# A fused decoder layer on one core: router work in groups of batches, full-height bias rows, bfloat16 maxima, turned context, written-out turns

## The chip, the cores and the metric

One core of a Trainium2 chip runs the whole program in one launch. The metric is the device time of that launch in microseconds (us). TensorE is called PE here, VectorE DVE, ScalarE ACT, GpSimd POOL and SyncE SP.

## The reference

For 32 batches of 128 tokens with 256 features the layer adds three terms in turn to x:

```
x = x + selfattention(layernorm(x))            # 16 heads of 16, weights fake-quantized to 8 bits, biases
x = x + crossattention(layernorm(x), context)  # rotary angles on q and k, no biases
x = x + experts(layernorm(x))                  # router over 8 experts, top 2, capacity 1024 rows
logits = xf @ Wr + br; topv, topi = top_k(logits, 2); gates = softmax(topv)
rank = cumsum(sel, axis=0) - sel; keep = (sel > 0) & (rank < cap)
h = gelu(xg @ W1 + b1); out = h @ W2 + b2       # per expert, on the rows that it keeps
```

A token's place in an expert is the number of earlier tokens, over all batches, that chose it.

## The kernel before, in words

The program has two blocks. `attention` (to about 770 us) makes both attentions and the router, batch by batch, and scatters each normalized row with its gates into a table in DRAM, once per chosen expert; `experts` then goes through eight experts of 1024 rows. The change lies in `attention`.

Three chains of stages run per batch: **a** (self-attention), **c** (cross-attention), **r** (router). Each engine has one list that is walked once per turn; an entry such as `c2.turn_x` means chain c, batch t - 2, stage `turn_x`. These lists (`PE_ORDER`, `ACT_ORDER`, `DVE_ORDER`, `POOL_ORDER`) fix the order on every engine; semaphores do the rest. `turns` writes out turns 0 to 4 and the last four, and puts turns 5 to 31 in a loop whose waits are computed from a register.

Inside a or c: DVE takes mean and variance (`norm_stats`, `norm_aggr`), POOL the reciprocal root (`ln_pool`), DVE applies them (`ln_dve_apply`, L278). PE turns the rows (`turn_x`, L291; for c also the context, L294), ACT and DVE split them into a high and a low part (L457, L536), PE projects q and k with three matmuls per block (`linear`, L303), and on chain a adds the bias by one matmul of a two-row weight of ones with a two-row bias, high and low part (L307, L411). c's q and k are rotated by DVE (L548 to L551) and POOL (`rotate`, L701), halved by ACT and DVE for float16 (L471, L560, L561) and turned by PE (`turn_q`, `turn_k`). PE makes the scores by rows only for the row maxima (`rows_a`, `rows_b`), DVE reduces them (`row_max`, L570) and splits them into a high and a low bfloat16 (`max_high`, `max_low`), PE turns these (`turn_max`), then makes the scores by columns and adds the negative maxima in PSUM through `sel_head` (`columns_a`, `columns_b`). ACT takes the exponentials, PE weighs v (`weigh`) and turns back, DVE divides, PE projects out, DVE adds to x (`residual`).

The router (`r`): PE turns and multiplies the normalized rows (`turn`, `logits`), DVE takes the best two (`top`, `which`), compares indices (`one_hot`), counts (`chosen`), ACT an exponential (`gate`), DVE the gates. PE ranks the 128 tokens by a triangular matmul plus one with `selsum`, the count over earlier batches, which POOL keeps (`count`). DVE turns ranks into slots (`ranks` to `place`), and POOL issues two indirect DMAs (`scatter`, L716). There is one buffer `r_xn`, so the rows of the next batch wait for the scatter of this one (`norm_apply`).

## Time and profile before

| | us |
|---|---|
| median of 3 runs | 1187.38 (1185.44 to 1188.23) |
| profiled execution, its own time | 1189.93 |
| its span, first to last instruction | 1188.2 |
| attention up to the first instruction of the experts (DVE, POOL, ACT) | 769.9 |
| PE, DVE, ACT, POOL busy | 1033.8, 826.4, 546.5, 407.9 |

A matmul's busy time overlaps the next one's; where the pace matters, distances between starts are read. Busy time is the mean over two different blocks, so the rows below are read by stretch.

### The profile page before, as it was taken

The numbers are of one execution on the slowest core, as the hardware profiler recorded it, in microseconds if no ns is written. First come the engines' busy times: TensorE is split into PE (matmuls) and PEld (weight loads), VectorE is DVE, ScalarE is ACT, GpSimd is POOL, SyncE is SP. The second block draws the span as 40 slices with busy tenths as digits, with TensorE's granted clock in tenths as the row PEclk, the third lists the DMA queues.
The fourth block names the chain that finished last, engine by engine and source line by source line (L and its number), as shares of the span: only waits on it lengthen the run. The fifth ranks groups of instructions, "written<-read, shape, count | busy, mean of one in ns | idle before, by whom it ended". The sixth has DMA issues, their size and how long they took to land. (4 is left out here: it accounts for less than half of the span.)

```text
span 1188.2 us, 29537 instructions
## 1 busy us (share of the span) xinstructions
PE 1033.8 (87%) x10817; PEld 844.8 (71%) x10817; DVE 826.4 (70%) x2478; ACT 546.5 (46%) x891; POOL 407.9 (34%) x537
## 2 busy tenths in 40 slices
...
DMA packets 48880, 65.24 MB, mean 55 GB/s; under 512 B 4466, under 2 KB 43703, under 8 KB 47696
## 3 DMA queue, kind: packets, MB, share of 16 engines
...
## 5 line engine op out<-in xcount | busy, mean ns | idle before, releaser
L1003 PE MATMUL o_bank<-w_hi,g_hi 128*128 128x256 f32 x512 | 151.9, 297 | 11.6 <-DVE g_lo L1111 11.6
L1031 ACT ACTIVATE act_out<-h_bank,b_now 128x512 f32<-128x512 f32 x128 | 87.1, 688 | 151.8 <-PE h_bank L986 135.1
L1003 PE MATMUL o_bank<-w_lo,g_hi 128*128 128x256 f32 x512 | 147.7, 288 | 0.0
L1003 PE MATMUL o_bank<-w_hi,g_lo 128*128 128x256 f32 x512 | 147.6, 288 | 0.0
L1109 DVE CAST g_hi<-act_out 128x512 fp32r<-128x512 f32 x128 | 87.0, 680 | 49.4 <-ACT act_out L1031 49.2
L1072 POOL TENSOR_TENSOR w_lo<-w_raw,w_hi 128x2048 fp32r<-128x2048 f32 x15 | 69.1, 4607 | 147.6 <-ACT w_hi L1044 79.5
L701 POOL TENSOR_TENSOR rot<-rope 128x512 f32<-128x512 f32 x32 | 41.0, 1280 | 211.2 <-DVE rope L551 211.2
L1003 PEld LDWEIGHTS o_bank<-w_hi,g_hi 128*128 128x128 f32 x512 | 100.2, 196 | 16.8 <-DVE g_lo L1111 16.7
L1134 DVE TENSOR_TENSOR y<-o_bank,b_t 128x256 f32<-128x256 f32 x64 | 27.2, 425 | 121.2 <-PE o_bank L1003 120.9
L1083 POOL DMA_INDIRECT out<-yw,token x64 | 104.4, 1631 | 16.4 <-issue 16.2
L489 ACT ACTIVATE a_p<-a_banks 128x1024 f32<-128x1024 f32 x64 | 62.1, 1024 | 96.2 <-PE a_banks L354 96.2
L986 PE MATMUL h_bank<-xT_hi,w_hi 128*128 128x512 f32 x256 | 101.5, 397 | 2.6 <-issue 2.6
L986 PE MATMUL h_bank<-xT_lo,w_hi 128*128 128x512 f32 x256 | 101.4, 396 | 0.0
L986 PE MATMUL h_bank<-xT_hi,w_lo 128*128 128x512 f32 x256 | 101.4, 396 | 0.0
L1003 PEld LDWEIGHTS o_bank<-w_lo,g_hi 128*128 128x128 f32 x512 | 100.1, 196 | 0.0
L1003 PEld LDWEIGHTS o_bank<-w_hi,g_lo 128*128 128x128 f32 x512 | 100.1, 196 | 0.0
L570 DVE TENSOR_REDUCE c_nmax<-c_banks 128x8 f32<-128x1024 f32 x64 | 78.4, 1225 | 29.3 <-PE c_banks L347 29.3
L1111 DVE TENSOR_TENSOR g_lo<-act_out,g_hi 128x512 fp32r<-128x512 f32 x128 | 88.6, 692 | 4.4
L273 POOL TENSOR_TENSOR c_var<-c_mv,eps 128x1 f32<-128x1 f32 x32 | 6.1, 189 | 227.1 <-DVE c_mv L269 227.1
L716 POOL DMA_INDIRECT expert_rows<-r_xn,r_sidx x64 | 69.9, 1093 | 27.5 <-issue 27.5
L570 DVE TENSOR_REDUCE a_nmax<-a_banks 128x8 f32<-128x1024 f32 x64 | 77.8, 1217 | 0.9 <-PE a_banks L347 0.8
L303 PE MATMUL c_banks<-c_w_hi,c_xT_hi 128*128 128x256 f32 x192 | 60.2, 314 | 13.5 <-DVE c_xT_lo L536 13.5
...
## 6 DMA issues: line engine op xcount, KB each, us to landing
...
expert_rows<-r_xn,r_sidx POOLq DMA_INDIRECT x64, 2.5
...
```

Of the source, the lines that this page charges most:

```text
L303: m = e.matmul(dst, l, w[:, j, i0:i0 + n, :].rearrange("p a d -> p (a d)"), start=k == 0, stop=(not bias and k == 3 * KT - 1))
L489: e.activation(t["p32"][:, half].rearrange("p o i q -> p (o i q)"), pair[s][half], ACT.Exp).then_inc(v[f"p_{tag}"], 1)
L570: ch.mark(e.tensor_reduce(t["nmax"][:, half * HALF:(half + 1) * HALF], pair[s][half].rearrange("p (i k) -> p i k", k=P), AX.X, ALU.max, ne ...
L701: e.tensor_tensor(rot[:].rearrange("p n d -> p (n d)"), rope[0][:].rearrange("p n d -> p (n d)"), rope[1][:].rearrange("p n d -> p (n d)") ...
L716: e.indirect_dma_start(xg, bass.IndirectOffsetOnAxis(R["sidx"][:, k:k + 1], 0), R["xn"][:], None, bounds_check=SLOTS - 1, oob_is_err=False ...
L986: mm = pe.matmul(h_bank[m % 4][:], w[:, j, m * P:(m + 1) * P], r[:, j, :], start=k == 0, stop=k == 3 * KT - 1)
L1003: mm = pe.matmul(o_bank[r % 2][:, 0:DIM], l[:, m, r * P:(r + 1) * P], w[:, m, :], start=k == 0, stop=k == 3 * MT - 1)
L1031: a.activation(act_out[m % 2][:], h_bank[m % 4][:], ACT.Gelu, bias=b1_now[:, m:m + 1]).then_inc(gelu_s, 1)
L1072: p.tensor_tensor(lo[:].rearrange("p j n -> p (j n)"), raw[:].rearrange("p j n -> p (j n)"), hi[:].bitcast(F32).rearrange("p j n -> p (j n ...
L1083: p.indirect_dma_start(out, bass.IndirectOffsetOnAxis(token[h][:, r:r + 1], 0), yw[h][:, r, :], None, bounds_check=TOKENS + CAP - 1, oob_i ...
L1109: d.tensor_copy(g_hi[h][:, m, :], act_out[m % 2][:]).then_inc(g_hi_s, 1)
L1111: d.tensor_tensor(g_lo[h][:, m, :], act_out[m % 2][:], g_hi[h][:, m, :].bitcast(F32), ALU.subtract).then_inc(g_lo_s, 1)
```

## The change

- The router's work behind `which` is done for groups of 8, 8, 8, 4, 2, 1 and 1 batches, in the turn of a group's last batch. `rank` ranks a whole group: one triangular matmul, one for each earlier batch in it, one for each earlier group (`total`). POOL makes the gates (`gap`, `gates`). Batch i of a group is scattered i turns after its end; the rows wait in a ring of 24.
- `bias2` and the weight of ones have 128 rows, all but two of the bias zero.
- The row maxima are written as bfloat16 at once; `max_high` and `max_low` go, `sel_head` halves.
- The context lies in DRAM already turned. PE's context turns go; ACT takes its high part (`split_ctx`), POOL its low part, and c's `split_x` on both engines shrinks to x.
- All turns are written out, and the four orders are others.

```diff
+GROUPS = (8, 8, 8, 4, 2, 1, 1)
+RING = 24
+GROUP_END = [sum(GROUPS[:g + 1]) - 1 for g in range(len(GROUPS))]
+GROUP_OF = [g for g, m in enumerate(GROUPS) for _ in range(m)]
...
 PE_ORDER = order_of("""
-    a1.columns_b r4.rank c2.project_v a0.turn_x c3.turn_o a1.weigh c3.project_out c2.turn_q a1.turn_back
-    c2.turn_k a0.project_qk r3.turn c2.rows_b a1.turn_o r3.logits a0.project_v c2.rows_a a1.project_out
-    a0.turn_q c2.turn_max c2.columns_a a0.turn_k c2.columns_b a0.rows_b a0.rows_a c1.turn_x c2.weigh
-    c1.project_qk a0.turn_max c2.turn_back a0.columns_a
+    a1.turn_x c3.turn_q c3.turn_k a2.turn_back a1.project_qk r4.turn c3.rows_b a2.turn_o r4.logits
+    a1.project_v c3.rows_a a2.project_out a1.turn_q c3.turn_max a1.turn_k c3.columns_a c3.columns_b a1.rows_b
+    c2.turn_x a1.rows_a c3.weigh a1.turn_max c2.project_qk a1.columns_b a1.columns_a c3.turn_back c2.project_v
+    r4.rank c3.turn_o a1.weigh c3.project_out
 """)
 ACT_ORDER = order_of("""
-    a0.split_x c2.split_v a1.take_o c2.turned_q r3.turned a0.split_qk a1.turned_o a0.split_v a0.turned_q
-    c2.exp_a c2.exp_b c1.split_x r3.gate c2.take_o a0.exp_a a0.exp_b c1.split_qk c2.turned_o
+    a1.exp_a c3.turned_o c2.split_qk c1.split_ctx r4.gate a1.take_o a0.split_x c2.turned_q c2.split_v
+    r3.turned a0.split_qk a1.turned_o a0.split_v a0.turned_q c2.exp_a c2.exp_b c1.split_x c2.take_o a0.exp_b
 """)
 DVE_ORDER = order_of("""
-    a0.norm_stats c4.residual a0.norm_aggr r4.norm_stats r4.norm_aggr a2.invert a0.norm_apply c3.turned_k
-    r4.norm_apply a2.normalize c3.max_b r4.logits a1.split_qk c3.max_a c3.max_high c3.max_low r4.top
-    c3.turned_max a2.residual c2.norm_stats c2.norm_aggr a1.turned_k c2.norm_apply r4.which r4.which_float
-    a1.max_b c2.split_x r4.one_hot a1.max_a a1.max_high r4.gate_sum a1.max_low r4.chosen r4.gate_first
-    a1.turned_max c2.rotate r4.gate_second c3.invert r4.ranks c3.normalize r4.rank_of r4.limit r4.place
-    c2.split_qk a0.split_x
+    r5.norm_aggr c4.turned_k r5.norm_apply a3.invert a3.normalize a1.norm_apply r6.rank_of c4.max_b r5.logits
+    a2.split_qk c4.max_a a3.residual c4.turned_max c3.norm_stats r5.top c3.norm_aggr a2.turned_k c3.norm_apply
+    a2.max_b a2.max_a c3.split_x r5.which r5.which_float r6.limit a2.turned_max r5.one_hot r6.place
+    a0.norm_stats r5.chosen r5.total c3.rotate c4.invert c4.normalize r5.ranks a0.norm_aggr c3.split_qk
+    c4.residual r4.norm_stats a1.split_x
 """)
 POOL_ORDER = order_of("""
-    a0.norm r4.norm c2.norm c2.rotate r4.count r4.scatter
+    c5.rotate r7.gap r7.gates c4.split_ctx a2.norm r6.norm c4.norm r7.scatter
 """)
 MAX_LAG = max(lag for order in (PE_ORDER, ACT_ORDER, DVE_ORDER, POOL_ORDER) for _, lag, _ in order)
 
...
+GROUPED = ("gap", "gate", "gates", "which_float", "one_hot", "chosen", "total", "rank", "ranks", "rank_of", "limit", "place")
+def instances(stage, b):
+    if stage in GROUPED:
+        return [g for g, end in enumerate(GROUP_END) if end == b]
+    if stage == "scatter":
+        return [i for i in range(BATCH) if GROUP_END[GROUP_OF[i]] + (i - GROUP_END[GROUP_OF[i]] - 1 + GROUPS[GROUP_OF[i]]) == b]
+    return [b] if 0 <= b < BATCH else []
 
...
-                    for j in range(KT):
-                        m = e.transpose(bk[2][:, DIM + j * P:DIM + (j + 1) * P], ctx_now[:, j * P:(j + 1) * P], ident[:])
                 m.then_inc(v["xT_ps"], 1)
...
-                    m = e.matmul(dst, ones2[:], bias2[:, i0:i0 + n, :].rearrange("p a d -> p (a d)"),
+                    m = e.matmul(dst, ones_r[:], bias2[:, i0:i0 + n, :].rearrange("p a d -> p (a d)"),
...
+                if s == "c":
+                    after(e, v["ctx_lo"], b)
...
+            def rank(g):
...
+                first, m = GROUP_END[g] + 1 - GROUPS[g], GROUPS[g]
+                ranks = room[:, DIM + EXPERTS:DIM + EXPERTS + m * EXPERTS].rearrange("p (b e) -> p b e", e=EXPERTS)
+                e.matmul(ranks, before[:], R["sel"][:, first:first + m, :], start=True, stop=False, skip_group_check=True)
+                for i in range(m - 1):
+                    e.matmul(ranks[:, i + 1:, :], onesb[:], R["sel"][:, first + i:first + i + 1, :].broadcast_to([P, m - 1 - i, EXPERTS]),
+                             start=False, stop=False, skip_group_check=True)
+                for i in range(g + 1):
+                    mm = e.matmul(ranks, onesb[:], R["total"][:, i:i + 1, :].broadcast_to([P, m, EXPERTS]), start=False,
+                                  stop=i == g, skip_group_check=True)
+                mm.then_inc(rv["rank_ps"], 1)
...
+            def split_ctx():
+                e.wait_ge(s_ctx, 16 * b + 16)
+                reuse(e, v["v_ps"], b)
+                e.activation(t["xT_hi"][:, 1].rearrange("p j q -> p (j q)"), ctx_now[:], ACT.Copy).then_inc(v["ctx_hi"], 1)
...
+                with nc.allow_low_precision("the shift of a softmax, the same in all its terms"):
+                    m = e.tensor_reduce(t["nm"][:, :, half * HALF // 2:(half + 1) * HALF // 2],
+                                        pair[s][half].rearrange("p (o i k) -> p o i k", o=2, k=P), AX.X, ALU.max, negate=True)
+                m.then_inc(v["nm"], 1)
 
...
             def norm_apply():
-                if not (isinstance(b, int) and b == 0):
-                    e.wait_ge(s_scat, b * 16 * TOPK)
-                ln_dve_apply(e, R, rv, b)
+                if b >= RING:
+                    e.wait_ge(s_scat[GROUP_OF[b - RING]], 16 * TOPK * GROUPS[GROUP_OF[b - RING]])
...
+                e.max_index(R["idx"][:, b, :], R["top"][:, b, :], R["logits"][:, b % 2, :]).then_inc(rv["which"], 1)
+            def which_float(g):
+                e.wait_ge(rv["which"], GROUP_END[g] + 1)
...
+            def total(g):
+                with nc.allow_low_precision("counts of at most sixteen"):
+                    m = e.tensor_reduce(R["total"][:, g + 1, :], R["sel"][:, of(g), :].rearrange("p b e -> p e b"), AX.X, ALU.add)
...
+            def ranks(g):
...
+                rank = bank["c"][1][:, DIM + EXPERTS:DIM + EXPERTS + m * EXPERTS].rearrange("p (b e) -> p b e", e=EXPERTS)
+                e.tensor_tensor(R["prod"][:, 0:GROUPS[g]], rank.unsqueeze(2).broadcast_to([P, m, TOPK, EXPERTS]), R["oh"][:, of(g)],
+                                ALU.mult).then_inc(rv["rank_read"], 1)
...
+            def split_ctx():
+                after(e, v["ctx_hi"], b)
+                e.tensor_tensor(t["xT_lo"][:, 1].rearrange("p j q -> p (j q)"), ctx_now[:],
+                                t["xT_hi"][:, 1].bitcast(F32).rearrange("p j q -> p (j q)"),
+                                ALU.subtract).then_inc(v["ctx_lo"], 1)
...
+            def gap(g):
+                e.wait_ge(rv["which"], GROUP_END[g] + 1)
+                ch.carry()
+                e.tensor_copy(R["xn"][:, row_of(g), FIRST], R["idx"][:, of(g), 0])
+                ch.mark(e.tensor_copy(R["xn"][:, row_of(g), TOKEN], token_of[:, of(g)]))
+                e.tensor_tensor(R["d"][:, of(g)], R["top"][:, of(g), 1], R["top"][:, of(g), 0], ALU.subtract).then_inc(rv["gap"], 1)
+
+            def gates(g):
+                after(e, rv["gap_exp"], g)
+                ch.link(e.tensor_tensor(R["s"][:, of(g)], R["e"][:, of(g)], one[:, 0:1].broadcast_to([P, GROUPS[g]]), ALU.add))
+                ch.link(e.tensor_tensor(R["g"][:, 0, of(g)], R["s"][:, of(g)], minus_one[:, 0:1].broadcast_to([P, GROUPS[g]]), ALU.pow))
+                ch.link(e.tensor_tensor(R["xn"][:, row_of(g), GATE], R["e"][:, of(g)], R["g"][:, 0, of(g)], ALU.mult))
+                ch.mark(e.tensor_tensor(R["xn"][:, row_of(g), GAP], R["g"][:, 0, of(g)], R["xn"][:, row_of(g), GATE], ALU.subtract))
+
...
             def scatter():
-                after(e, rv["sidx"], b)
+                after(e, rv["sidx"], GROUP_OF[b])
+                ch.wait()
...
+                    e.indirect_dma_start(xg, bass.IndirectOffsetOnAxis(R["sidx"][:, b, k:k + 1], 0), R["xn"][:, b % RING, :], None,
+                                         bounds_check=SLOTS - 1, oob_is_err=False).then_inc(s_scat[GROUP_OF[b]], 16)
...
+            for t in range(BATCH + MAX_LAG):
...
+                for s, lag, stage in order:
+                    for b in instances(stage, t - lag):
+                        if stage in GROUPED:
+                            route(eng, *args, None)[stage](b)
+                        else:
+                            (route if s == "r" else layer)(eng, *args, *(() if s == "r" else (s,)), b)[stage]()
...
-                sp.wait_ge(ev["c"]["xT_ps"], b)
-                sp.dma_start(ctx_now[:], ctx[bass.ds(b, 1)].rearrange("b s d -> (b s) d")).then_inc(s_ctx, 16)
+                sp.wait_ge(ev["c"]["ctx_lo"], b)
+                sp.dma_start(ctx_now[:], ctx[bass.ds(b, 1)].rearrange("b c q -> (b c) q")).then_inc(s_ctx, 16)
...
-            for off in (0, HDIM, P // 2, P // 2 + HDIM):
+            for off in (0, P // 2):
-                                        pattern=[[-1, HEADS], [0, P]], channel_multiplier=1))
+                                        pattern=[[-1, HALF], [0, P]], channel_multiplier=1))
-            e.memset(ones2[:].bitcast(F32), 1.0)
+            e.memset(ones_r[:].bitcast(F32), 1.0)
...
+            e.memset(bias2[:].bitcast(F32), 0.0)
...
+    return np.ascontiguousarray(ctx.transpose(0, 2, 1).reshape(BATCH, KT, P, SEQ).transpose(0, 2, 1, 3).reshape(BATCH, P, KT * SEQ))
```

POOL before, turn 4, the last one that is written out ahead of the loop (a loop turn has the same operations): the norms of a, r and c, the rotation `rot`, the count, an operation on a spare tile that carries the wait for the slots `r_sidx`, and the two scatter DMAs.

```order
L273 TENSOR_TENSOR a_var<-a_mv,eps 128x1 [waits a_ln_stats]
L274 TENSOR_TENSOR a_rstd<-a_var,minus_half 128x1 [waits pool_chain]
L273 TENSOR_TENSOR r_var<-r_mv,eps 128x1 [waits r_ln_stats]
L274 TENSOR_TENSOR r_rstd<-r_var,minus_half 128x1 [waits pool_chain]
L273 TENSOR_TENSOR c_var<-c_mv,eps 128x1 [waits c_ln_stats]
L274 TENSOR_TENSOR c_rstd<-c_var,minus_half 128x1 [waits pool_chain]
L701 TENSOR_TENSOR rot<-rope 128x512 [waits c_qk_lo,c_rope_read]
L721 TENSOR_TENSOR selsum<-selsum,r_sel 128x8 [waits r_rank_ps]
L77 TENSOR_TENSOR pool_spare<-pool_spare 128x1 [waits r_sidx]
L716 DMA expert_rows<-r_xn,r_sidx 8192x260 [waits rows_zeroed]
L716 DMA expert_rows<-r_xn,r_sidx 8192x260
```

POOL in the change, one ordinary turn:

```order
L715 TENSOR_TENSOR rot<-rope 128x512 [waits c_qk_lo,c_rope_read]
L720 TENSOR_TENSOR c_xT_lo<-ctx_now,c_xT_hi 128x256 [waits c_ctx_hi]
L288 TENSOR_TENSOR a_var<-a_mv,eps 128x1 [waits a_ln_stats]
L289 TENSOR_TENSOR a_rstd<-a_var,minus_half 128x1 [waits pool_chain]
L288 TENSOR_TENSOR r_var<-r_mv,eps 128x1 [waits r_ln_stats]
L289 TENSOR_TENSOR r_rstd<-r_var,minus_half 128x1 [waits pool_chain]
L288 TENSOR_TENSOR c_var<-c_mv,eps 128x1 [waits c_ln_stats]
L289 TENSOR_TENSOR c_rstd<-c_var,minus_half 128x1 [waits pool_chain]
L79 TENSOR_TENSOR pool_spare<-pool_spare 128x1 [waits pool_chain,r_sidx]
L751 DMA expert_rows<-r_xn,r_sidx 8192x260 x2
```

In a loop of turns the DMAs stood right ahead of a's norm; now they stand behind c's, and the rotation opens the turn, with the context's low part (`c_xT_lo`) behind it.

DVE before, a loop turn, from the aggregate of c's norm (`c_mv`) to the low part of c's input; `a_nmax` are a's row maxima, one half each:

```order
L269 BN_AGGR c_mv<-c_stats 128x2
L565 COPY a_kT<-a_banks 128x1024 [waits a_kT_ps]
L278 TENSOR_SCALAR c_xn<-x_all,c_mv,c_rstd 128x256 [waits c_rstd,c_xT_ps]
L67 REGISTER_ALU
L629 TENSOR_TENSOR r_d<-r_top 128x1 [waits dve_chain]
L630 MAX_INDEX r_idx<-r_top,r_logits 128x8
L67 REGISTER_ALU
L634 CAST r_idxf<-r_idx 128x2 [waits dve_chain]
L570 TENSOR_REDUCE a_nmax<-a_banks 128x8 [waits a_s_b]
L536 TENSOR_TENSOR c_xT_lo<-c_banks,c_xT_hi 128x512 [waits c_xT_hi]
```

DVE in the change, same place:

```order
L284 BN_AGGR c_mv<-c_stats 128x2
L597 COPY a_kT<-a_banks 128x1024 [waits a_kT_ps]
L301 TENSOR_SCALAR c_xn<-x_all,c_mv,c_rstd 128x256 [waits c_rstd,c_xT_ps]
L602 TENSOR_REDUCE a_nm<-a_banks 128x2x4 [waits a_s_b]
L602 TENSOR_REDUCE a_nm<-a_banks 128x2x4 [waits a_s_a]
L568 TENSOR_TENSOR c_xT_lo<-c_banks,c_xT_hi 128x256 [waits c_xT_hi]
L651 MAX_INDEX r_idx<-r_top,r_logits 128x8 [waits dve_chain]
L608 COPY a_nmT<-a_banks 128x128 [waits a_nmT_ps]
```

The low part `c_xT_lo` now stands behind both halves of a's maxima, and the router's index behind it; the cast of the indices is gone from ordinary turns.

POOL's last turns in the change, from the router's norm of batch 31:

```order
L288 TENSOR_TENSOR r_var<-r_mv,eps 128x1 [waits r_ln_stats]
L289 TENSOR_TENSOR r_rstd<-r_var,minus_half 128x1 [waits pool_chain]
L79 TENSOR_TENSOR pool_spare<-pool_spare 128x1 [waits pool_chain,r_sidx]
L751 DMA expert_rows<-r_xn,r_sidx 8192x260 x2
L79 TENSOR_TENSOR pool_spare<-pool_spare 128x1 [waits pool_chain,r_sidx]
L751 DMA expert_rows<-r_xn,r_sidx 8192x260 x2
L79 TENSOR_TENSOR pool_spare<-pool_spare 128x1 [waits pool_chain,r_sidx]
L751 DMA expert_rows<-r_xn,r_sidx 8192x260 x2
L79 TENSOR_TENSOR pool_spare<-pool_spare 128x1 [waits pool_chain,r_sidx]
L751 DMA expert_rows<-r_xn,r_sidx 8192x260 x2
L79 TENSOR_TENSOR pool_spare<-pool_spare 128x1 [waits r_which]
L733 CAST r_xn<-r_idx 128x1
```

Four batches are scattered between the norm of batch 31 and its gates; before, only batch 31's own scatter was left there:

```order
L273 TENSOR_TENSOR r_var<-r_mv,eps 128x1 [waits r_ln_stats]
L274 TENSOR_TENSOR r_rstd<-r_var,minus_half 128x1 [waits pool_chain]
L721 TENSOR_TENSOR selsum<-selsum,r_sel 128x8 [waits r_rank_ps]
L77 TENSOR_TENSOR pool_spare<-pool_spare 128x1 [waits r_sidx]
L716 DMA expert_rows<-r_xn,r_sidx 8192x260 x2
```

Batch 31's gates and scatter now stand behind eight DMAs of other batches.

## Rows read from the trace of the kernel before

**Rows 1.** Table by stretch: stretch, length, PE, PEld, DVE, ACT, POOL busy, clock, DMA share, GB/s.

```profile
300.39:321.69 21.30, 19.33 (x264) 14.84 (x264) 17.82 (x64) 11.80 (x21) 6.13 (x11) 1.00 0.07 25
```

**Rows 2.** Timeline of ACT: start, us, line; c's high part, batches 0 to 3, 31.

```profile
63.82 0.60 ACT L457 ACTIVATE c_xT_hi<-c_banks 128x512 fp32r<-128x512 f32 x1 [1.72 <-PE c_banks L294]
...
83.04 0.60 ACT L457 ACTIVATE c_xT_hi<-c_banks 128x512 fp32r<-128x512 f32 x1 [0.51 <-PE c_banks L294]
...
103.48 0.60 ACT L457 ACTIVATE c_xT_hi<-c_banks 128x512 fp32r<-128x512 f32 x1 [0.50 <-PE c_banks L294]
...
124.81 0.60 ACT L457 ACTIVATE c_xT_hi<-c_banks 128x512 fp32r<-128x512 f32 x1 [0.51 <-PE c_banks L294]
...
721.16 0.60 ACT L457 ACTIVATE c_xT_hi<-c_banks 128x512 fp32r<-128x512 f32 x1 [0.56 <-PE c_banks L294]
```

**Rows 3.** Timeline of PE, one loop turn; in brackets idle time and its releaser.

```profile
304.18 0.61 PE L328 MATMUL c_banks<-ident,c_tq 128*128 128x128 f16 x8
...
307.86 0.44 PE L430 MATMUL c_banks<-ident,r_xn 128*128 128x128 f32 x2 [0.30 <-DVE r_xn L278]
...
309.88 0.28 PE L303 MATMUL a_banks<-a_w_hi,a_xT_lo 128*128 128x256 f32 x1
310.00 0.28 PE L303 MATMUL a_banks<-a_w_lo,a_xT_hi 128*128 128x256 f32 x1
310.21 0.38 PE L307 MATMUL a_banks<-bias,ones 2*128 2x256 f32 x1
310.52 0.40 PE L347 MATMUL c_banks<-c_kT,c_qT 64*128 64x128 f16 x8
...
312.22 0.62 PE L328 MATMUL a_banks<-ident,a_tq 128*128 128x128 f16 x8
...
316.12 0.38 PE L294 MATMUL c_banks<-ident,ctx_now 128*128 128x128 f32 x2
...
317.91 0.39 PE L303 MATMUL c_banks<-c_w_hi,c_xT_hi 128*128 128x256 f32 x1 [0.40 <-DVE c_xT_lo L536]
```

**Rows 4.** Timeline of DVE, the same turn.

```profile
306.47 0.41 DVE L278 TENSOR_SCALAR a_xn<-x_all,a_mv,a_rstd 128x256 f32 x1 [0.69 <-POOL a_rstd L274]
...
312.22 0.18 DVE L578 CAST c_nm<-c_nmax 128x32 bf16<-128x32 f32 x1
...
315.52 0.15 DVE L629 TENSOR_TENSOR r_d<-r_top 128x1 f32<-128x1 f32 x1
...
315.94 1.22 DVE L570 TENSOR_REDUCE a_nmax<-a_banks 128x8 f32<-128x1024 f32 x1
...
317.17 0.69 DVE L536 TENSOR_TENSOR c_xT_lo<-c_banks,c_xT_hi 128x512 fp32r<-128x512 f32 x1
```

**Rows 5.** Timeline of POOL, the same turn.

```profile
300.42 1.28 POOL L701 TENSOR_TENSOR rot<-rope 128x512 f32<-128x512 f32 x1 [6.63 <-DVE rope L551]
...
303.06 1.21 POOL L716 DMA_INDIRECT expert_rows<-r_xn,r_sidx  x1 [0.55 <-issue]
...
305.56 0.22 POOL L273 TENSOR_TENSOR a_var<-a_mv,eps 128x1 f32<-128x1 f32 x1
```

**Rows 6.** Timelines of PE and DVE in the drain, batch 31.

```profile
722.92 0.39 PE L303 MATMUL c_banks<-c_w_hi,c_xT_hi 128*128 128x256 f32 x1
...
728.91 0.42 DVE L561 TENSOR_TENSOR c_tk<-rot,c_tk 128x256 f16<-128x256 f32 x1
```

**Rows 7.** Timelines of POOL and DVE in the setup.

```profile
7.33 8.44 POOL L809 TENSOR_SCALAR_AFFINE_SELECT sel_head<-sel_head 128x2048 bf16<-128x2048 bf16 x4
...
7.37 2.10 DVE L849 TENSOR_SCALAR w_raw<-w_raw 128x256 f32<-128x256 f32 x1
```

**Rows 8.** Timelines of DVE and POOL at the end of the drain.

```profile
734.61 0.41 DVE L278 TENSOR_SCALAR r_xn<-x_all,r_mv,r_rstd 128x256 f32<-128x256 f32 x1 [2.67 <-DMA expert_rows<-r_xn,r_sidx]
...
753.28 0.57 POOL L274 TENSOR_TENSOR r_rstd<-r_var,minus_half 128x1 f32<-128x1 f32 x1
...
761.84 0.98 POOL L716 DMA_INDIRECT expert_rows<-r_xn,r_sidx  x1 [0.30 <-issue]
```

222 lines of the change are left out of this document (90 added, 132 removed).

## Prediction

> **What bounds the kernel now.** I read the table by stretch first. In one loop turn of the attention part, 21.30 us long, PE is busy 19.33 us, DVE 17.82, ACT 11.80 and POOL 6.13 [rows 1]: two engines nearly full, neither without gaps, so the turn is set by a loop of waits between them. The timeline of ACT then gives the turn lengths by one instruction per batch, the high part of c's input: 19.22 us, 20.44, 21.33, and from there to the last batch 596.35 us in 28 turns, 21.30 each [rows 2]. The first two lack the router, whole or in part. All 31 distances make 657.34 us, over half of the time; the expert part behind it is not touched.
>
> The timeline of PE cuts the turn at three starts: c.turn_q (304.18), a.turn_q (312.22), c.project_qk (317.91) [rows 3]. This gives three stretches: A of 8.04 us, B of 5.69, C of 7.57 to the next c.turn_q at 325.48. Both orders put the same PE work into each of them but for two small items (a.turn_max goes from C to B; a.turn_x only changes its place in C). So the change can be priced stretch by stretch.
>
> What ends the waits: in A, PE stands 0.30 us for the router's rows `r_xn` [rows 3], which DVE writes behind `a_xn`, which had waited 0.69 for POOL's `a_rstd` [rows 4]; POOL was late because the scatter's two DMAs, released by `r_sidx` of the same turn, stood ahead of a's norm: from 303.06 until that starts at 305.56, 2.50 us [rows 5]. In B, PE stands 0.40 for DVE's `c_xT_lo` [rows 3].
>
> **The change part by part.**
>
> *Bias rows.* The matmul with two rows starts 0.21 us behind the one ahead of it, where its neighbours follow at 0.12, and what follows it starts 0.31 later [rows 3]: 0.09 + 0.19 = 0.28 more than a full one. There are three per turn, all in A: 0.84 us. The Trainium skill speaks against this: "TensorE: Matmul & The Clock Gate", section "Step-by-step: what each phase is for", says that loading a weight takes time by its columns and that the row count doesn't matter, so padding to 128 would give nothing. The row is of this kernel, so the sum takes the row; by the rule A would be 0.84 longer (a rival, below).
>
> *Scatter behind the norms, and a ring of 24 rows.* The 0.30 us wait in A goes, with the 0.69 behind it, as the two DMAs now stand behind c's norm, which POOL reaches long before its next rotation. A = 8.04 - 0.84 - 0.30 = **6.90 us**, all PE work.
>
> *Maxima as bfloat16.* Two small DVE operations per layer go, 0.18 us for one [rows 4]; on c's side 0.36 us of B, taken as two of them with no gap. *Router by groups.* The four router operations between `c_xn` and a's first row maximum go behind it: 0.42 us, from 315.52 to 315.94 [rows 4]. *Context turned.* Two PE turns go, 0.38 us [rows 3], and c's low part shrinks to half. That is all in B, but B gives most back: a's second row maximum (1.22 us [rows 4]) now stands ahead of `c_xT_lo`, as the order rows show, and PE's a.turn_max ahead of c.project_qk waits for it as well. B = 5.69 - 0.36 - 0.42 + 1.22 - 0.27 (`c_xT_lo` took 0.69 [rows 4], a DVE operation of half the width 0.42 [rows 6]) = 5.86, about **5.8 us**, with PE waiting for DVE in it. The two PE turns taken out there gain nothing by themselves.
>
> *Stretch C* is held by two things. The chain project_qk, rotate on DVE, rotate on POOL, ACT's halves, DVE's low parts takes 6.41 us where nothing stands in its way: in the drain from 722.92 to 728.91 + 0.42 [rows 6]. Of PE's gaps, 21.30 - 19.33 = 1.97 us [rows 1], 0.70 were placed above; if between half and all of the other 1.27 lies in C, PE's own work there is 6.3 to 6.9. The longer of chain and work decides, and I take **6.7 us**.
>
> Turn: 6.9 + 5.8 + 6.7 = **19.4 us** in place of 21.30. Bounds: from below 19.33 - 0.84 - 0.38 = 18.1, PE's busy time without any gap [rows 1, 3]; from above 21.30 - 0.84 - 0.30 = 20.16, only A's cuts. I take 19.4 as the only value that follows each stretch; it lies near the middle of the two ends. 31 turns at 1.9 us are 59 us, less 2 because the first two turns have no router to thin out: **-57**.
>
> *Group turns.* Where a group ends, POOL does eight small operations for the gates (0.22 us for one like them [rows 5], 0.57 for the power [rows 8]; some 2.2 us together, and a wait for ACT) ahead of the a and r norms, DVE its grouped operations, PE 9 to 11 small matmuls in place of 2. Below: nothing, as A's slack for the norms hides it. Above: 2.5 us each. Five such turns fall into the 31; I take 1 us each: **+5**.
>
> *Setup.* POOL's four selections of `sel_head`, 8.44 us, become two of half the size, and DVE's quantization operations wait for them: one took 2.10 us while they ran [rows 7]. About 6 us go from POOL, but a memset of 128x1024 comes, and a row of memsets without gaps holds DVE too. Between 1 and 6; I take **-3**.
>
> *Tail.* The router's rows no longer wait for the scatter of the batch before: 2.67 us in the drain [rows 8]. But in the turn of batch 30 POOL now has the scatters of batches 23, 27, 29 and 30, eight DMAs or 10.0 us at 2.50 a batch [rows 5], between batch 31's norm (done at 753.85) and its gates. 763.9, then 2.2 for the gates and 2.5 for its own scatter: 768.6, where the last DMA ended at 762.82 [rows 8]. With the operation ahead of each scatter it is more; with the 2.67 it is less. From +2 to +8; I take **+5**.
>
> *Unrolled turns:* 0, see the rival. PE's 60 rank matmuls in all, for 64, cost nothing either. The new work on POOL (the context's low part) and on ACT (its high part) is hidden: both wait for others for long in each turn [rows 1].
>
> Sum: -57 + 5 - 3 + 5 = **-50 us** against the profiled execution's 1189.93 (1188.2 of span and 1.7 around it), so 1139.9; that execution lies 2.55 above the median of 1187.38, so **1137**.
>
> **The rivals.**
>
> *PE alone sets the turn (15%).* If DVE, now lighter by some 3 us a turn, is never late in B, the turn is 18.1: 40 us less, 1097. For it: the first turn, without router but with all that is removed elsewhere, took only 19.22 [rows 2]. Against it: the three long operations of DVE in a row ahead of c.project_qk.
>
> *A two-row weight costs nothing extra (8%).* If the 0.31 us behind it belongs to the instruction that follows, A stays 7.74 and the turn 20.2: 26 us more, 1163. For it speaks the rule named above; against it that it stands behind all three.
>
> *POOL holds DVE (20%).* The trace shows DVE standing for the whole of a POOL operation: 2.10 us while one of four selections (8.44 / 4 = 2.11) ran [rows 7]. In the new order POOL's subtraction of the context starts when ACT has finished c's halves and the context's high part, and just then DVE makes `c_tq` and `c_tk`, both inputs in SBUF, the last step of C's chain. POOL's rotation, twice as wide, took 1.28 us [rows 5], so about 0.64 is an estimate for the hold: C gets 0.35 to 0.64 longer, 11 to 20 us, up to 1157. "SBUF — State Buffer", section "Who interferes with whom", of the Trainium skill says that a DVE instruction with two SBUF inputs contends with a GpSimd instruction that reads SBUF; no row here shows that pair.
>
> *Slower: code that is loaded as it runs (4%).* 27 turns of a loop become code that each engine meets once. If its loading held an engine by more than 50 / 27 = 1.9 us a turn, the kernel would be slower than before; at 3 us it would take 1218. Against it: the first full turn is already written out in the kernel before and took 21.33 us, as long as a loop turn's 21.30 [rows 2].
>
> *The new order finds another wait and the turn stays (3%):* 1187.
>
> **How the numbers follow.** The forecast, a turn between 19.0 and 19.9, has 50%: 1125 to 1153, likeliest 1137. The range takes in the turn from 18.4 (31 us less, 1107) to 20.2 (26 us more, 1163) and leaves out most of the first rival and the last two: 1107 to 1164. A measurement here can tell 0.2%, 2.4 us, from no change. Faster by more: 93%; within it 3%; slower 4%.
>
> **What would show it.** Right: turns of about 19.4 us between c's high parts; the three stretches at 6.9, 5.8 and 6.7; bias matmuls that follow at 0.12 to 0.24; PE's longest wait in front of c.project_qk, for DVE; first batch 1 to 6 us earlier; POOL scattering between batch 31's norm and its gates. Wrong: a turn under 18.8 (no wait left in B) or over 20; `c_tk` longer than 0.42 us beside POOL's subtraction; the instruction behind a full bias matmul still 0.3 late; gaps on PE that nothing releases.

## The result, and the profile after

The changed kernel takes **1134.07 us** (median of 4 runs, 1131.75 to 1135.15) where the kernel before took 1187.81 on the same chip; the ratio is 0.9544, 95% interval 0.9517 to 0.9571. The forecast was 1137 in a range of 1107 to 1164. The profiled execution took 1134.7 us, its span is 1132.6, 55.6 less than before.

First the turns. The timeline of ACT (start, us, line) at c's high part, batches 0, 16 to 18 and 31:

```profile
55.41 0.38 ACT L483 ACTIVATE c_xT_hi<-c_banks 128x256 fp32r<-128x256 f32 x1 [1.50 <-PE c_banks L312]
...
366.08 0.39 ACT L483 ACTIVATE c_xT_hi<-c_banks 128x256 fp32r<-128x256 f32 x1
...
385.26 0.39 ACT L483 ACTIVATE c_xT_hi<-c_banks 128x256 fp32r<-128x256 f32 x1
...
408.10 0.39 ACT L483 ACTIVATE c_xT_hi<-c_banks 128x256 fp32r<-128x256 f32 x1
...
663.01 0.38 ACT L483 ACTIVATE c_xT_hi<-c_banks 128x256 fp32r<-128x256 f32 x1
```

The first stands at 55.41 where it was 63.82 [rows 2], 8.4 us earlier. The ordinary turn is 19.18 (385.26 - 366.08; 19.17 for most), in place of 21.30: 2.13 us less. The next, in which a group of eight ends, takes 22.84. All 31 distances make 607.60 us, 49.7 less than the 657.34 before.

The table by stretch for an ordinary turn, a group's turn and 3.5 us within it (stretch, length, PE, PEld, DVE, ACT, POOL busy, clock, DMA share, GB/s) answers to [rows 1]:

```profile
308.56:327.73 19.17, 18.07 (x261) 14.57 (x257) 14.63 (x43) 11.70 (x21) 6.69 (x12) 1.00 0.09 30
385.26:408.10 22.84, 19.89 (x271) 15.95 (x267) 16.02 (x49) 11.77 (x22) 8.23 (x18) 0.93 0.07 25
400.38:403.90 3.52, 3.52 (x20) 2.92 (x20) 2.77 (x5) 1.11 (x3) 0.00 (x0) 0.52 0.00 0
```

In the ordinary turn PE is busy 18.07 of 19.17 us, DVE only 14.63 (17.82 before). In the third stretch PE ran at a granted clock of 0.52, its lower level (1.2 GHz).

The timeline of PE in the ordinary turn (in brackets idle time and its releaser), with the cuts of [rows 3]:

```profile
310.11 0.23 PE L394 MATMUL a_banks<-identb,a_nm 128*128 128x128 bf16 x1 [0.20 <-DVE a_nm L602]
310.43 0.38 PE L321 MATMUL c_banks<-c_w_hi,c_xT_hi 128*128 128x256 f32 x1
...
317.22 0.62 PE L348 MATMUL c_banks<-ident,c_tq 128*128 128x128 f16 x8
...
320.19 0.38 PE L450 MATMUL c_banks<-ident,r_xn 128*128 128x128 f32 x2
...
322.31 0.28 PE L325 MATMUL a_banks<-bias,ones_r 128*128 128x256 f32 x1
322.52 0.40 PE L367 MATMUL c_banks<-c_kT,c_qT 64*128 64x128 f16 x8
...
323.94 0.62 PE L348 MATMUL a_banks<-ident,a_tq 128*128 128x128 f16 x8
...
327.07 0.41 PE L312 MATMUL c_banks<-ident,c_xn 128*128 128x128 f32 x2 [0.42 <-DVE c_xn L301]
...
327.99 0.30 PE L407 MATMUL c_banks<-c_p,c_v 128*32 128x128 f32 x2 [0.18 <-ACT c_p L520]
```

Stretch A goes from c.turn_q (317.22) to a.turn_q (323.94): 6.72 us. C goes from c.project_qk (310.43) to 317.22: 6.79. B is the rest of 19.17, 5.66. The wait for `r_xn` in front of 320.19 is gone, and the bias matmul is followed at 0.21 (322.31 to 322.52) where it was 0.31. All the waits that the trace marks on PE in a turn are in B: 0.42 for `c_xn` (327.07), 0.18 for `c_p` (327.99) and 0.20 for `a_nm` (310.11, in the turn before), and none in front of c.project_qk.

The group's turn: POOL (first fence) from ACT's exponential of the gates on, PE (second) at the router's rows.

```profile
393.54 0.38 POOL L739 TENSOR_TENSOR r_s<-r_e,one 128x8 f32<-128x8 f32 x1 [1.42 <-ACT r_e L546]
394.00 1.68 POOL L740 TENSOR_TENSOR r_g<-r_s,minus_one 128x8 f32<-128x8 f32 x1
...
396.21 0.74 POOL L720 TENSOR_TENSOR c_xT_lo<-ctx_now,c_xT_hi 128x256 fp32r<-128x256 f32 x1
...
397.94 0.55 POOL L289 TENSOR_TENSOR r_rstd<-r_var,minus_half 128x1 f32<-128x1 f32 x1
```

```profile
399.00 0.44 PE L450 MATMUL c_banks<-ident,r_xn 128*128 128x128 f32 x2 [1.94 <-DVE r_xn L301]
...
400.63 0.41 PE L321 MATMUL a_banks<-a_w_hi,a_xT_lo 128*128 128x256 f32 x1
400.85 0.42 PE L321 MATMUL a_banks<-a_w_lo,a_xT_hi 128*128 128x256 f32 x1
```

The wait for ACT (1.42 us) and the power over eight columns (1.68) stand ahead of the context's low part and of the norms; `r_rstd` is written at 398.49, PE stands 1.94 us for `r_xn`, and the matmuls of 256 columns then follow at 0.22 (400.63 to 400.85) where it was 0.12 [rows 3]: that is the stretch at the lower clock. The wait and the clock are two losses: in one run below a turn with the same wait kept its full clock.

The tail on POOL, with the first instruction of the experts' block at its end:

```profile
692.04 0.54 POOL L289 TENSOR_TENSOR r_rstd<-r_var,minus_half 128x1 f32<-128x1 f32 x1
...
692.90 1.14 POOL L751 DMA_INDIRECT expert_rows<-r_xn,r_sidx  x1 [0.16 <-issue]
...
704.45 0.56 POOL L740 TENSOR_TENSOR r_g<-r_s,minus_one 128x1 f32<-128x1 f32 x1
...
707.80 0.97 POOL L751 DMA_INDIRECT expert_rows<-r_xn,r_sidx  x1 [0.30 <-issue]
715.80 0.11 POOL L1202 MEMSET spare<- 128x16 f32 x1 [7.03 <-POOLq L163]
```

From the norm of batch 31 at 692.04 to the last DMA at 708.77 POOL works with hardly a gap, four scatters ahead of the gates. From `c_xT_hi` of batch 31 to 715.80 are 52.8 us, where it was 48.7.

The setup, POOL and DVE, answers to [rows 7]:

```profile
6.25 2.32 POOL L829 TENSOR_SCALAR_AFFINE_SELECT sel_head<-sel_head 128x1024 bf16<-128x1024 bf16 x2
...
12.54 0.23 POOL L848 MEMSET onesb<- 128x128 bf16 x1
```

```profile
25.57 0.40 DVE L279 BATCH_NORM_STATS2 a_stats<-x_all 128x6 f32<-128x256 f32 x1
```

The selections of `sel_head` take 2.32 us in place of 8.44, POOL's constants end at 12.77 in place of 18.40, and DVE's first statistics of a start at 25.57 in place of 31.21: 5.6 us.

So the span's 55.6 us are 8.4 up to the first batch, 49.7 in the turns, minus 4.1 in the tail, and 1.5 in the experts' stage (416.8 for 418.3), which nothing in the change touches; in the runs below the same stage took 412 to 421, so that 1.5 is no finding.

### The profile page after: what moved, and what is told of

It reads as the page before. It is cut to its first block and busy times, and to the rows that moved or that the text cites. A ratio compares the mean times of both kernels' runs of the same rounds, so it can differ in the third digit from the quotient of the medians.

```text
span 1132.6 us, 27646 instructions
## 1 busy us (share of the span) xinstructions
PE 999.8 (88%) x10749; PEld 839.1 (74%) x10749; DVE 729.6 (64%) x1869; ACT 544.5 (48%) x898; POOL 435.4 (38%) x594
## 5 line engine op out<-in xcount | busy, mean ns | idle before, releaser
L602 DVE TENSOR_REDUCE c_nm<-c_banks 128x8 bf16<-128x1024 f32 x64 | 78.3, 1224 | 12.3 <-PE c_banks L367 10.4
L602 DVE TENSOR_REDUCE a_nm<-a_banks 128x8 bf16<-128x1024 f32 x64 | 75.3, 1217 | 0.6 <-PE a_banks L367 0.6
L751 POOL DMA_INDIRECT expert_rows<-r_xn,r_sidx x64 | 65.8, 1028 | 17.4 <-issue 16.9
L1075 ACT ACTIVATE yw<-y,gate 128x256 f32<-128x256 f32 x64 | 30.3, 511 | 84.9 <-DVE y L1158 84.9
```

What stands on the lines that cost most here:

```text
L602: m = e.tensor_reduce(t["nm"][:, :, half * HALF // 2:(half + 1) * HALF // 2], pair[s][half].rearrange("p (o i k) -> p o i k", o=2, k=P), A ...
L751: e.indirect_dma_start(xg, bass.IndirectOffsetOnAxis(R["sidx"][:, b, k:k + 1], 0), R["xn"][:, b % RING, :], None, bounds_check=SLOTS - 1, ...
L1075: a.activation(yw[h][:, r, :], y[h][:, r, :], ACT.Copy, scale=gate[h][:, r:r + 1]).then_inc(s_yw[h], 1)
```

## The experiments

Twelve kernels, timed beside the kernel before (its medians on these chips were 1185.5 to 1189.4).

**Bias matmuls at two rows** in the changed kernel.

```diff
-m = e.matmul(dst, ones_r[:], bias2[:, i0:i0 + n, :]...
+m = e.matmul(dst, ones_r[0:2, :], bias2[0:2, i0:i0 + n, :]...
...
-e.matmul(dst, ones_r[:], bias2[:, 3, :]...
+e.matmul(dst, ones_r[0:2, :], bias2[0:2, 3, :]...
```

> The changed kernel with the bias matmuls back at two rows. My theory: each costs 0.28 us more than a full one, three per turn, and A is PE work without a gap, so the turn goes from 19.17 to about 20.0 us and the time from 1134 to about 1160. In the changed trace the three full ones are spaced 0.13 and 0.23 where the two-row ones were 0.21 and 0.32, but what follows still starts 0.21 to 0.31 behind: if only the first half of the term is real, the turn gets 0.3 us longer, 1144. Rival (the rows of a weight do not matter, the Trainium skill, TensorE: Matmul & The Clock Gate, section Step-by-step: what each phase is for): no change, 1132 to 1136.

1161.45 us (1157.31 to 1166.14), ratio 0.9785 [0.9750, 0.9820]; the turn 19.99. Timeline of PE:

```profile
333.36 0.50 PE L325 MATMUL a_banks<-bias,ones_r 2*128 2x512 f32 x1
333.79 0.44 PE L450 MATMUL c_banks<-ident,r_xn 128*128 128x128 f32 x2
...
336.06 0.38 PE L325 MATMUL a_banks<-bias,ones_r 2*128 2x256 f32 x1
336.37 0.40 PE L367 MATMUL c_banks<-c_kT,c_qT 64*128 64x128 f16 x8
```

The matmul of 256 columns is followed at 0.31 again (336.06 to 336.37), that of 512 at 0.43, where it was 0.23 in the changed kernel. The whole term, 0.82 us a turn, is real. The edit cuts the rows of both operands, the ones and the bias, so it does not say which of them costs it.

**The same padding alone, in the kernel before.**

```diff
-ones2 = sb("ones2", [2, P], F32R)
+ones2 = sb("ones2", [P, P], F32R)
...
-bias2 = sb("bias2", [2, 4, DIM], F32R)
+bias2 = sb("bias2", [P, 4, DIM], F32R)
...
+e.memset(bias2[:].bitcast(F32), 0.0)
...
-e.scalar_tensor_tensor(bias2[:], ...
+e.scalar_tensor_tensor(bias2[0:2], ...
```

> The kernel before with only the bias rows padded to 128. My theory: the bias matmuls get as fast as in the changed kernel, but PE's wait for the router's rows in A (0.30 us) grows by what is saved ahead of it, so less than all of it is seen: turn 20.7 to 21.0, time 1170 to 1180. If the loop of waits through DVE and POOL sets the turn alone: 21.3, 1187 to 1190 (a memset of about 1 us comes in the setup). If PE alone did: 20.5, 1163. If the rows do not matter: 1187 to 1190, and the distances of the bias matmuls stay at 0.21 and 0.31.

1177.35 us, ratio 0.9912 [0.9887, 0.9938]; the turn 21.10, longer than the 20.7 to 21.0 expected. Timeline of PE, at the router's rows and at c.turn_max, and c.turn_max in the kernel before:

```profile
326.38 0.44 PE L430 MATMUL c_banks<-ident,r_xn 128*128 128x128 f32 x2 [0.50 <-DVE r_xn L278]
...
331.00 0.23 PE L374 MATMUL c_banks<-identb,c_nm 128*128 128x128 bf16 x1
```

```profile
312.69 0.23 PE L374 MATMUL c_banks<-identb,c_nm 128*128 128x128 bf16 x1
```

Of 0.82 us only 0.20 came through, and the starts show where the rest went. What the first of the three matmuls saves ends in front of `r_xn`, where the wait is 0.50 in place of 0.30. The second's 0.2 comes through. The third's 0.28 ends at c.turn_max, which starts 0.75 behind a.turn_q (330.25) where it was 0.47: in both kernels it starts 0.06 behind the low part of c's split maxima on DVE. So two waits for DVE swallow the faster matmuls, and the router's rows are only one of them.

**POOL's gates behind the norms**, in the changed kernel.

```diff
-c5.rotate r7.gap r7.gates c4.split_ctx a2.norm r6.norm c4.norm r7.scatter
+c5.rotate r7.gap c4.split_ctx a2.norm r6.norm r7.gates c4.norm r7.scatter
```

> The changed kernel with POOL's gates of a group behind the a and r norms instead of ahead of them; the gap stays where it was. My theory of the group turns: the gates and their wait for ACT, 4.7 us on POOL, make the router's norm late, PE stands 1.94 us for its rows and then runs slower for some 3 us. Then the three turns of the groups of eight fall from 22.8 to 24.3 us to below 20.5, and the time by 9 to 13 us, to 1121 to 1125. Rival: the rank matmuls on PE and the grouped operations on DVE make these turns long: less than 3 us fall, 1131 to 1134.

1122.48 us (1122.15 to 1124.53), ratio 0.9457 [0.9441, 0.9472]. The same group's turn on POOL, then the table by stretch:

```profile
391.67 0.55 POOL L289 TENSOR_TENSOR r_rstd<-r_var,minus_half 128x1 f32<-128x1 f32 x1
...
392.48 1.70 POOL L740 TENSOR_TENSOR r_g<-r_s,minus_one 128x8 f32<-128x8 f32 x1
```

```profile
381.46:400.61 19.15, 18.16 (x271) 14.84 (x267) 16.04 (x49) 11.77 (x22) 8.42 (x18) 1.00 0.09 29
```

`r_rstd` now comes at 392.22, the power behind it; the turn is 19.15 at full clock, as short as an ordinary one, with all of its rank matmuls. So the group's turns were long because of POOL's order; only 0.2 to 0.6 us is left in the turn behind each group of eight.

**Batches 16 to 31 scattered two per turn.**

```diff
-... if GROUP_END[GROUP_OF[i]] + (i - ...) == b]
+... if GROUP_END[GROUP_OF[i]] + (i - ...) // (2 if i >= 16 else 1) == b]
```

> The changed kernel with the batches 16 to 31 scattered two per turn, so that one batch instead of four stands on POOL between the norm of batch 31 and its gates. My theory of the tail: POOL works without a gap from the norm to the last DMA, three batches fewer at 2.65 us each; batch 31's slots are ready at 698.7, so the last DMA ends near 701 in place of 708.8, and the time falls by 7 us, to 1127. Rival: the DMAs that now stand two by two in the turns 23 to 28 hold the norms there, and give 3 us or more back: 1130 or above.

1133.32 us (1131.77 to 1139.33): no gain. The last DMA ended 42.4 us behind c's high part of batch 31 instead of 45.8, but two turns, those ending at batches 27 and 31, grew to 22.16 and 21.75 us. POOL and PE in the second:

```profile
648.90 0.20 POOL L79 TENSOR_TENSOR pool_spare<-pool_spare 128x1 f32<-128x1 f32 x1 [3.68 <-DVE r_sidx L697]
...
654.65 1.28 POOL L715 TENSOR_TENSOR rot<-rope 128x512 f32<-128x512 f32 x1
```

```profile
657.97 0.95 PE L348 MATMUL c_banks<-ident,c_tq 128*128 128x128 f16 x8 [3.04 <-DVE c_tk L593]
```

The scatter of a group's first batch waits for the group's slots (`r_sidx`), two batches then stand ahead of the rotation, and PE waits 3.04 us for `c_tk`. The rival's effect, by another way than it was put: what costs is the wait for the slots with the DMAs behind it.

This trace also shows what the clock adds to a group's turn. In the turns of its first two groups of eight the lists are those of the changed kernel, and PE waits 1.94 and 1.95 us for `r_xn`; yet they took 24.17 and 21.43 us, where the changed kernel's took 22.75 and 22.84. PE and the table by stretch, in the second:

```profile
399.73 0.44 PE L450 MATMUL c_banks<-ident,r_xn 128*128 128x128 f32 x2 [1.95 <-DVE r_xn L301]
```

```profile
399.70:408.70 9.00, 8.26 (x135) 6.48 (x135) 8.41 (x21) 5.26 (x9) 0.73 (x2) 1.00 0.03 10
```

Behind the same wait the clock stayed at 1.00. So the wait alone makes a turn 2.3 us longer (21.43 for 19.17), and what a group's turn takes beyond that goes with the lower clock.

**The scatter between rotation and norms**, as in the kernel before.

```diff
-c5.rotate r7.gap r7.gates c4.split_ctx a2.norm r6.norm c4.norm r7.scatter
+c5.rotate r7.gap r7.gates r8.scatter c4.split_ctx a2.norm r6.norm c4.norm
```

> The changed kernel with POOL's scatter back between the rotation and the norms, as in the kernel before (one turn later than the group allows, so that it waits for nothing). My theory of A: two DMAs, 2.65 us, fill the 1.9 us in which POOL waits for ACT's high part of the context, and push the norms of a and r back by 0.7 to 1.0 us; PE needs the router's rows 0.4 us after DVE writes them, so it stands 0.3 to 0.6 us in every turn: turn 19.5 to 19.8, time 1143 to 1153. Rival (DVE's lighter load alone removed that wait, POOL's order did nothing): 1132 to 1136.

1175.67 us, ratio 0.9905 [0.9874, 0.9936], far more than the 1143 to 1153 expected. Ordinary turns with a scatter went from 19.17 to 19.55, as expected; but in the groups' turns gates and DMAs now add up. PE in an ordinary and in a group's turn:

```profile
322.89 0.44 PE L450 MATMUL c_banks<-ident,r_xn 128*128 128x128 f32 x2 [0.18 <-DVE r_xn L301]
...
406.26 0.69 PE L450 MATMUL c_banks<-ident,r_xn 128*128 128x128 f32 x2 [5.29 <-DVE r_xn L301]
```

0.18 us for `r_xn` in one, 5.29 in the other, which took 27.8 us; behind that wait PE ran 7.2 us at a granted clock of 0.50.

**The context back on PE** (old layout in DRAM; `split_ctx` gone from ACT and POOL).

```diff
+for j in range(KT):
+    m = e.transpose(bk[2][:, DIM + j * P:DIM + (j + 1) * P], ctx_now[:, j * P:(j + 1) * P], ident[:])
-e.tensor_tensor(t["xT_lo"][:, 0]..., bk[2][:, 0:DIM], t["xT_hi"][:, 0]...
+e.tensor_tensor(t["xT_lo"][:]..., bk[2][:, 0:n * DIM], t["xT_hi"][:]...
```

> The changed kernel with the context in its old layout: PE turns it, ACT and DVE split x and context together, POOL does nothing for it. My prediction said that the two PE turns gain nothing by themselves, as B is held by DVE. The changed trace shows B with three waits of 0.2 to 0.4 us on PE and a longer low part (0.69 for 0.42) right ahead of c.project_qk, so B should get 0.2 to 0.5 us longer: turn 19.4 to 19.7, time 1140 to 1150. If PE's work counts in full beside it: 19.8 or more, 1154. If POOL's subtraction cost anything of its own (by holding DVE or the norms), some of that comes back: 1134 or below.

1131.86 us, the same as the changed kernel, below the 1140 to 1150 expected. PE at a.turn_max and c.project_qk in an ordinary turn, and at the router's rows in a group's turn:

```profile
313.05 0.23 PE L397 MATMUL a_banks<-identb,a_nm 128*128 128x128 bf16 x1 [0.28 <-DVE a_nm L605]
...
313.64 0.39 PE L326 MATMUL c_banks<-c_w_hi,c_xT_hi 128*128 128x256 f32 x1 [0.36 <-DVE c_xT_lo L571]
...
402.58 0.44 PE L453 MATMUL c_banks<-ident,r_xn 128*128 128x128 f32 x2 [0.97 <-DVE r_xn L301]
```

The ordinary turn is 19.51, with a new wait of 0.36 for `c_xT_lo`: c.project_qk starts 0.59 behind a.turn_max where it was 0.32 (310.11 to 310.43), as the low part is at full width again. That is 0.27 of the 0.34. But a group's turn is only 20.8, since the context is gone from the queues ahead of the norms (the wait for `r_xn` is 0.97, and PE keeps its full clock behind it). Two effects, then, that cancel. The next experiment separates them.

**The context back on PE, and the gates behind the norms** (both edits).

> The context in its old layout, as in the run with it on PE, but with POOL's gates behind the norms. That run took 1132, the same as the changed kernel, with ordinary turns of 19.51 in place of 19.17 us and turns of the groups of eight 1.3 us longer than the others in place of 3.6 to 5.1. My theory: the two effects cancelled by chance, since POOL's and ACT's work for the context stands in the queues of the group turns; with the gates out of the way only the 0.34 us a turn is left, so the time is 1122.5 + 10.5 = 1133 (1130 to 1136). Rival (PE's two turns are hidden, and the longer turns are given back elsewhere): 1120 to 1125.

1133.05 us, ratio 0.9525 [0.9474, 0.9576], beside 1122.48 for the late gates alone; turns of 19.52, the group's among them. The turned context is worth 0.34 us a turn, some 10 us, and the changed kernel gave that away in its group turns.

**Maxima in two parts again**, `sel_head` at twice the size.

```diff
-... c4.max_a a3.residual ...
+... c4.max_a c4.max_high c4.max_low a3.residual ...
-... a2.max_b a2.max_a c3.split_x ...
+... a2.max_b a2.max_a a2.max_high a2.max_low c3.split_x ...
```

> The changed kernel with the row maxima written as float32 and split into a high and a low part again, and sel_head at twice the size. My theory: two DVE operations of 0.18 us on a's side lie on the path to a.turn_max, which PE reaches 0.20 after DVE, so the turn gets 0.2 to 0.4 us longer; c's two lie in A where PE has work for 0.25 us. The setup gets some 5 us longer (two more selections of twice the size, which hold DVE's quantization). Time 1145 to 1153. Rival (DVE has room, only the setup counts): turn 19.17, 1138 to 1141.

1163.72 us, ratio 0.9809 [0.9778, 0.9839], above the 1145 to 1153 expected; the turn 19.96. PE:

```profile
321.84 0.23 PE L399 MATMUL c_banks<-identb,c_nm 128*128 128x128 bf16 x1
...
322.26 0.61 PE L353 MATMUL a_banks<-ident,a_tk 128*128 128x128 f16 x8 [0.19 <-DVE x_all L637]
...
327.17 0.23 PE L399 MATMUL a_banks<-identb,a_nm 128*128 128x128 bf16 x1 [0.54 <-DVE a_nm L617]
```

a.turn_max waits 0.54 where it was 0.20. c's two operations, for which I saw cover, cost more: c.turn_max starts 0.75 behind a.turn_q (321.09) where it was 0.46, and a's residual comes late, for which PE now waits 0.19 in front of a.turn_k, 0.12 later than before. So c's two cost 0.41 and a's two 0.34. The first batch is 4.5 us later.

**The maxima alone, in the kernel before** (the reverse edit).

> The kernel before with only the maxima written as bfloat16 at once and the smaller sel_head. Taken back in the changed kernel this was worth 0.79 us a turn, twice my term of 0.36. If it is worth the same by itself, the turn is 20.5 us and the time 1187 - 24 - 5 = 1158. My theory is that in the kernel before the loop through the scatter holds the turn, so less comes through: 0.2 to 0.6 us a turn, time 1163 to 1177. If only the setup gains: 1182.

1168.76 us, ratio 0.9823 [0.9784, 0.9862]; the turn 20.87, 0.43 less, the first batch 4.0 us earlier. That is about half of the 0.79 that the part is worth behind the new order; of the bias a quarter came through (0.20 of 0.82).

**The kernel before with all turns written out.**

```diff
-for t in range(MAX_LAG + 1): ...
-with eng.Fori(MAX_LAG + 1, BATCH) as t: ...
-for t in range(BATCH, BATCH + MAX_LAG): ...
+for t in range(BATCH + MAX_LAG):
+    if chain: chain.turn()
+    one(t)
```

> The kernel before with all 36 turns written out and nothing else changed. My prediction put the unrolling at 0: turns of 21.30, time 1185 to 1190. Rival (code that is loaded as it runs holds an engine): turns of 21.5 us or more from the sixth on, 1194 or above. Rival (the loop's registers and branches cost something): turns below 21.2 and 1183 or below.

1186.83 us, ratio 1.0010 [0.9987, 1.0034]: nothing. Ordinary turns are 21.21 instead of 21.30; in its one profile two early turns of 25.3 and 22.5 us take that back. In the first PE waits 0.70 us for `r_xn` and soon after runs 10.2 us at a granted clock of 0.51 (117.30 to 127.50). In the second it keeps its full clock; there DVE waits 1.24 us for a scatter to land before it writes `r_xn`, and PE 1.70 for that. Whether loading code started either was not tried; after the fifth turn only two are over 21.5 us (21.56 and 21.83), so it does not hold the engines turn by turn.

**Sixteen groups of two**, gates behind the norms.

```diff
-GROUPS = (8, 8, 8, 4, 2, 1, 1)
+GROUPS = (2,) * 16
...
-return [i for i in range(BATCH) if GROUP_END[GROUP_OF[i]] + (i - ...) == b]
+return [i for i in range(BATCH) if min(i + 2, 31) == b]
```

> The changed kernel with the gates behind the norms and sixteen groups of two batches, each scattered two turns after its place in the list: the router's work as often as every second turn, DVE with its eleven small operations in each of these, PE with 4 to 19 rank matmuls for a group. If thinning out the router is what made B and C shorter (my term of 0.42 us, and DVE's lighter load), the turns get 0.3 to 0.8 us longer on the mean and the time goes from 1122.5 to 1132 to 1147. Rival (the place of the router behind the maxima is enough, its frequency does not matter): below 1128.

1117.31 us (1115.52 to 1121.83), ratio 0.9392 [0.9355, 0.9429]; turns of 19.13 to 19.35 but for the first and the last. My theory of the router falls: whether its small operations come in every eighth or every second turn makes no difference to the turn, in the place where the new order has them. Every turn was not tried. Groups of eight are no gain over groups of two. The last DMA ended 44.2 us behind `c_xT_hi` of batch 31, for 46.7 with the late gates alone.

**Best: late gates, groups of 8, 8, 8, 4, 2, 2, and scatters, up to batch 27, out of the turns that make their slots.**

```diff
-GROUPS = (8, 8, 8, 4, 2, 1, 1)
+GROUPS = (8, 8, 8, 4, 2, 2)
-return [i for i in range(BATCH) if GROUP_END[GROUP_OF[i]] + (i - ...) == b]
+return [i for i in range(BATCH) if (i + 8 if i < 16 else 16 + i // 2 if i < 26 else 29 if i < 30 else 31) == b]
```

> The changed kernel with the gates behind the norms, with groups of 8, 8, 8, 4, 2 and 2, and with the scatters moved: batches 0 to 15 one turn later than before, 16 to 25 two per turn, 26 to 29 in the turn of batch 29, 30 and 31 in the last. My theory: the gates alone gave 1122.5; in the tail only one group of two is left behind the router of batch 31, whose slots are ready some 36 us behind its c_xT_hi, so the last DMA ends 41 us behind that in place of 46.7, and the time is 1115 to 1119. In the run with the scatters moved early the same DMAs cost 3 us in two turns because the first of a group waited for its slots ahead of the rotation; here none of the groups up to batch 25 is scattered in the turn that makes its slots, so those turns should stay below 20 us. Rival (pairs of DMAs ahead of the rotation hold it anyway): turns of batches 24 to 28 of 20 us or more, time 1121 to 1125.

**1116.25 us** (1113.78 to 1121.28, 6 runs), ratio 0.9386 [0.9356, 0.9415], 18 us under the changed kernel; sixteen groups of two are within its interval. POOL at the end:

```profile
691.00 0.97 POOL L751 DMA_INDIRECT expert_rows<-r_xn,r_sidx  x1 [0.30 <-issue]
699.00 0.11 POOL L1202 MEMSET spare<- 128x16 f32 x1 [7.02 <-POOLq L163]
```

The last DMA ends 40.3 us behind `c_xT_hi` of batch 31 (651.64), and all distances but the first (20.04) and the last (18.24) are 19.15 to 19.37 us, so the pairs of DMAs hold nothing where no slots are waited for.

## Why the prediction held, and where its steps did not

*A, 6.9 us forecast, 6.72 measured.* Right in its sum: the bias matmuls, put at 0.84, are worth 0.82 when taken back, and the scatter in front of the norms 0.38 in an ordinary turn. That sum came at 0.28 for each of three; the starts give 0.29, 0.18 and 0.28. One sign of being wrong did show: behind the third full matmul a.turn_q still starts 0.31 later (323.63 to 323.94), as it did behind two rows; there the whole gain lies ahead of the matmul. Alone the bias gave 0.20, so it needs other parts beside it to count in full. Which of them was not tried: the scatter's new place takes away the wait for `r_xn`, the bfloat16 maxima take 0.29 from PE's way to c.turn_max. The Trainium skill ("TensorE: Matmul & The Clock Gate", "Step-by-step: what each phase is for") says that a weight's row count does not matter for the time to load it; by that rule the first experiment would have changed nothing. It was 27 us, and the measurement decides.

*B, 5.8 forecast, 5.66 measured, by other waits.* I had PE's longest wait in front of c.project_qk, for DVE. There is none there; the longest is 0.42 for `c_xn`, behind POOL's norm, and 0.20 for `a_nm`. Of the terms, the maxima were mis-sized: 0.36 for c, which costs 0.41 when taken back, and nothing for a, which costs 0.34. The router's 0.42 is not a matter of every eighth turn against every second, as sixteen groups show; that it comes from its place behind the maxima was not tried by itself. The turned context is worth 0.34 a turn: 0.27 of it is c's low part, put at just that, so the two PE turns gain less than 0.1 by themselves, nearly the nothing that was put.

*C, 6.7 forecast, 6.79 measured.* PE has work without a marked wait up to c.turn_q at 317.22, and the chain's last step, `c_tk`, ends at 317.17 (DVE, below): the two ends that I weighed came out together, and which of them holds is not shown.

*Turn, 19.4 forecast, 19.17 measured.* The parts taken back one by one make 0.82 + 0.79 + 0.38 + 0.34 = 2.33 us, and the loop 0.09; that is more than the 2.13 of the whole, so they overlap.

*Group turns, 5 us forecast, about 13 measured.* This is the term that failed: "A's slack for the norms hides it" at one end, 2.5 us at the other. The three groups of eight cost 3.6, 3.7 and 5.1 us, and up to 0.7 in the turn behind. I took 0.57 for the power, which was that of one column; over eight it is 1.68. I named the wait for ACT without a price (1.42). And I did not think of the clock: the wait of 1.94 us makes some 2.3 us of each of these turns, PE's lower clock behind it the rest (3.5 us at 0.52 in one; 0.61 over the 8.7 us behind the third). With the gates moved about 1 us is left in all, so the mechanism (gates ahead of the norms) was right and its size was not.

*Setup, 3 us forecast, 8.4 measured up to the first batch.* 5.6 of it lie in the setup, within my 1 to 6; 2.8 more come from the first batch's own chain, which I had not counted.

*Tail, +5 forecast, +4.1 measured*, by the eight DMAs as put.

*Unrolled turns, 0 forecast*: no difference within 0.3%.

So the turn was 7 us better than forecast (0.23 in 31 turns), the groups 8 us worse, setup and first batch 5 us better; that the sum came within 3 us of the median is in part luck, as these misses cancel. (The lower end of the range, 1137 less 31, is 1106 and not 1107.)

Of the rivals, PE alone (1097) did not come: 1.10 us without work on PE are left in each turn, 0.80 of them marked waits. POOL did not hold DVE either. POOL's subtraction, without and with DVE beside it, and DVE at that time:

```profile
43.71 0.73 POOL L720 TENSOR_TENSOR c_xT_lo<-ctx_now,c_xT_hi 128x256 fp32r<-128x256 f32 x1 [14.68 <-ACT c_xT_hi L489]
...
316.75 1.00 POOL L720 TENSOR_TENSOR c_xT_lo<-ctx_now,c_xT_hi 128x256 fp32r<-128x256 f32 x1 [1.90 <-ACT c_xT_hi L489]
```

```profile
316.75 0.42 DVE L593 TENSOR_TENSOR c_tk<-rot,c_tk 128x256 f16<-128x256 f32 x1
```

The subtraction starts with `c_tk`, as forecast, and it is POOL that takes longer, 1.00 us for 0.73; `c_tk` takes 0.42 as before. In the group's turn, where DVE stands idle at that time, POOL's takes 0.74 (396.21, above). The Trainium skill names this pair as contending for a shared port ("SBUF — State Buffer", "Who interferes with whom"); the trace agrees that they contend, and shows which side paid.
